# A recommendation tower on one core: every second macro gathers the feature of the largest one-hot table as well

## The chip, the cores and the metric

The kernel runs on one core of a Trainium2 chip, in one launch. The metric is device time in microseconds (us), the median of several runs. PE is TensorE's matmul side, DVE is VectorE, ACT is ScalarE, POOL is GpSimd and SP is SyncE, which here only issues transfers.

## What is computed

For each of 2048 samples, 27 embedding rows of 128 numbers are looked up, one from each table; all 351 dot products of two different rows are formed; these and 16 dense inputs go through a network of 512, 256 and 1 outputs. Ten tables have 1000 rows, eight have 1250, eight have 12500 and one has 125000.

```python
e = jnp.stack([tbl_0[ids[:, 0]], ..., tbl_26[ids[:, 26]]], axis=1)   # 2048 x 27 x 128
dot = jnp.einsum('bnd,bmd->bnm', e, e)
z = dot.reshape(2048, 27 * 27)[:, idx]                               # the 351 pairs i < j
h = jnp.concatenate([z, dense_ctx], axis=1)
h = jnp.maximum(h @ W_top1 + b_top1, 0.0)
h = jnp.maximum(h @ W_top2 + b_top2, 0.0)
y = h @ W_top3
```

## The kernel before

**Tiles.** The batch is cut into 8 macros of 256 samples, each of two tiles of 128; macro m has tiles 2m and 2m+1. The 27 features are split once: 16 are gathered, and the 11 of the smallest tables (ten of 1000 rows, one of 1250) are looked up with one-hot matrices. The table of 1250 rows comes last, k = 10; it is the largest of the one-hot tables.

**Gathered features.** GpSimd issues one indirect DMA for each feature of each tile (L260), 128 rows of 512 bytes, four to a group. A group fills one of seven `rows` buffers (RING, L70) and waits until the group seven earlier has been transposed (L256). TensorE's `turn_rows(t)` (L276) transposes a tile's four groups into PSUM banks with four matmuls each, and ScalarE's `copy_turned` (L468) copies each bank into `emb`.

**One-hot features.** Groups 0 to 4 are two tables each, group 5 is the table of 1250 rows alone. At the start each table is loaded from HBM by SP (`load_table`, L178), rounded by ScalarE (`round_table`, cast at L463) and its rest is made by VectorE (`make_rest`, L587), so that a high and a low part stay in SBUF. The loads pass through four staging places (STAGE, L87): three in `emb[2]` and one in `byj`. For each macro and group SP brings the ids, copied to all partitions (`load_ids`, L186), ScalarE shifts them (`shift_ids`, L484), VectorE compares them (`make_hot`, L600) into one of four `hot` buffers, one unit at a time, and TensorE's `look_up(m, g)` (L286, matmuls L302 and L304) multiplies: 4 units of 8 matmuls for a pair of tables, 5 units of 4 matmuls for group 5. `copy_looked_up` (L488) copies the bank to `emb`. `look(m, g)` below means such a look-up, `hot(m, g)` its one-hots, and `turn(t)` the transposes of a tile.

**Banks.** Transposes and look-ups share four PSUM banks in the order of `bank_uses` (L91); each use waits until the use four earlier has been copied out.

**Pairs and network.** `products(t)` (L310) makes the dot products of a tile with 128 small matmuls, spread over the units of look-ups. VectorE transposes the blocks (`turn_blocks`) and packs the pairs of a macro with seven copies (`pack_pairs`, L626). `turn_feats` (L327 for its matmuls), `layer1` (L332), `layer2` (L338) and `layer3` (L377) run one to two macros behind; `copy_y` (L660) takes layer3's result.

**Order.** It is written out by hand, one list for each engine. TensorE, for macro m: turn(2m), look(m,4), look(m,5), layer3(m-2), look(m+1,0) with the first half of products(2m), turn_feats(m-1), look(m+1,1) with the second half, layer1(m-1), turn(2m+1), layer2(m-1), look(m+1,2), look(m+1,3) with products(2m+1). Before macro 0 stand look(0,0) to look(0,3). VectorE's macro (L672) makes hot(m,4) to its end, hot(m,5), pack_pairs(m-1), then hot(m+1,0) with copy_y(m-2) in between. A one-hot stays in its order behind whatever stands ahead of it there. In the last macro, layer1(6) carries products(14), the last group of tile 15 is turned late, and the network runs on halves.

SP's list at the start is: ids and tables by turns, the ids of macro 1's group 0, the weights (1.2 MB), and then the ids of each macro.

## Time and profile before

| | us |
|---|---|
| median of 3 runs | 383.27 |
| lowest, highest | 382.91, 385.34 |
| the profiled execution | 382.3 |
| its span | 380.5 |
| busy: PE, DVE, POOL, ACT | 346.1, 259.2, 252.6, 159.3 |

The profile is of one execution; its span runs from the first instruction to the last, and 1.8 us of that execution's time lie outside it. Busy time leaves out the issuing of an instruction. Instructions overlap on PE, so the start of one to the start of the next is the better measure there. Starts in a timeline are in us from the span's start. A wait in brackets stands behind the instruction that waited, with what released it.

### The profile page before, as it was taken

To read this page: it belongs to the slowest core of one execution; us is meant where nothing else is said; L and a number is where in the kernel's file an instruction comes from. 1 tells how busy PE (TensorE), PEld (TensorE's weight loads), DVE (VectorE), ACT (ScalarE), POOL (GpSimd) and SP (SyncE) were. 2 spreads that over 40 slices of the span, in tenths; PEclk is the share of its full clock that TensorE was granted. 3 is DMA by queue.
4 is the path that set the end of the run, shared out by engine and by line. 5 is a ranking of instruction groups with operands and counts; after the bars stand their busy time and mean duration, and the time that the engine had idled before them with its cause. 6 is when DMAs were issued, how large, how long until landed. Compare 5 with 4: busy or idle time off the path is not lost.

```text
span 380.5 us, 13757 instructions
## 1 busy us (share of the span) xinstructions
PE 346.1 (91%) x6222; PEld 315.3 (83%) x6222; DVE 259.2 (68%) x334; ACT 159.3 (42%) x302; POOL 252.6 (66%) x266
## 2 busy tenths in 40 slices
PE   0585699999999999999999999999999999999996
PEld 0574598998899898998899898997999898997785
DVE  3794688889638991879729892779828993673231
ACT  3655644362345333362354425353353525331311
POOL 3888877777777777777777774777657775772000
PEclk9999699999999999999999999999999999999999
DMA  8999844334233442344223431343314331120000
GB/s 184 256 246 231 220 106 102 111 80 113 64 82 87 108 99 51 94 103 107 74 63 103 106 93 43 81 107 94 88 39 112 103 93 54 54 58 23 3 3 2
DMA packets 18494, 36.52 MB, mean 96 GB/s; under 512 B 5676, under 2 KB 7477, under 8 KB 18436
## 3 DMA queue, kind: packets, MB, share of 16 engines
q1 hardware_dynamic: 9844, 18.59, 19.6%
q0 software_dynamic: 8192, 16.79, 17.8%
q8 instruction: 49, 0.80, 0.9%
q10 hardware_dynamic: 400, 0.26, 0.3%
q14 instruction: 9, 0.07, 0.1%
HBM read 35.61 MB, written 0.01 MB: 94 GB/s over the span
## 4 chain that ended last, share of the span: by engine, by line
PE 82%; DVE 7%; DMA 7%; ACT 2%; issue 2%; SPq 1%; ACTq 0%
PE look L302 22%; PE look L304 19%; PE prod L319 13%; PE mlp L332 11%; PE look L282 7%; PE mlp L338 7%; DMA byj<-in_tbl 5%; DVE hot L600 3%; DMA emb<-in_tbl 2%; PE mlp L327 2%; DVE feats L646 1%; DVE table_lo L587 1%; ACT table_hi L463 1%; PE look L332 1%; PE look L338 1%
## 5 line engine op out<-in xcount | busy, mean ns | idle before, releaser
L260 POOL DMA_INDIRECT rows<-in_tbl,index x256 | 251.6, 983 | 92.0 <-issue 76.0
L600 DVE TENSOR_SCALAR hot<-shifted 125x1056 fp32r<-125x1056 f32 (+3 forms) x200 | 207.3, 1074 | 76.6 <-PE look L304 70.3
L302 PE MATMUL look<-hot,table_hi 125*128 125x256 f32 x720 | 182.4, 293 | 22.8 <-DVE table_lo L587 17.2
L304 PE MATMUL look<-hot,table_lo 125*128 125x256 f32 x720 | 174.1, 282 | 0.0
L302 PEld LDWEIGHTS look<-hot,table_hi 125*128 125x128 f32 x720 | 137.6, 191 | 28.7 <-issue 12.9
L304 PEld LDWEIGHTS look<-hot,table_lo 125*128 125x128 f32 x720 | 137.8, 191 | 0.2
L484 ACT ACTIVATE shifted<-id_rows,shifts 125x512 f32<-125x512 int32 (+1 forms) x96 | 61.0, 685 | 69.1 <-DVE hot L600 67.2
L493 ACT COPY emb<-look 128x256 f32<-128x256 f32 (+1 forms) x96 | 35.3, 457 | 67.2 <-PE look L304 48.8
L319 PEld LDWEIGHTS prod<-emb 128*26 128x26 f32 x4096 | 43.4, 103 | 12.8 <-issue 1.7
L319 PE MATMUL prod<-emb 128*26 128x26 f32 x4096 | 53.2, 191 | 0.8 <-issue 0.3
L332 PE MATMUL mlp<-feats_t,w_sb 128*128 128x256 f32 (+3 forms) x192 | 42.8, 373 | 1.4 <-DVE feats_t L608 0.7
L468 ACT COPY emb<-look 128x512 f32<-128x512 f32 x64 | 37.5, 687 | 5.6 <-PE look L282 5.6
L332 PEld LDWEIGHTS mlp<-feats_t,w_sb 128*128 128x128 f32 (+1 forms) x192 | 34.0, 189 | 6.3 <-DVE feats_t L608 0.9
L282 PE MATMUL look<-ident,rows 128*128 128x128 f32 x256 | 32.6, 278 | 5.9 <-ACT emb L493 5.9
L282 PEld LDWEIGHTS look<-ident,rows 128*128 128x128 f32 x256 | 28.5, 142 | 8.1 <-ACT emb L493 7.1
L622 DVE STREAM_TRANSPOSE byj<-prod 128x832 f32<-128x832 f32 x16 | 16.7, 1043 | 20.9 <-PE prod L319 20.9
L338 PE MATMUL mlp<-h,w_sb 128*128 128x256 f32 (+1 forms) x128 | 27.4, 367 | 0.0
L338 PEld LDWEIGHTS mlp<-h,w_sb 128*128 128x128 f32 x128 | 22.6, 190 | 3.0 <-ACT h L517 0.4
L501 ACT ACTIVATE h<-mlp 128x512 f32<-128x512 f32 x14 | 8.4, 597 | 28.3 <-PE mlp L332 28.3
L587 DVE TENSOR_TENSOR table_lo<-emb,table_hi 125x1024 fp32r<-125x1024 f32 x8 | 9.7, 1222 | 5.6 <-ACT table_hi L463 5.6
L511 ACT ACTIVATE h<-mlp,b_sb 128x256 f32<-128x256 f32 x14 | 5.9, 472 | 17.2 <-PE mlp L338 17.2
L463 ACT CAST table_hi<-emb 125x1024 fp32r<-125x1024 f32 x8 | 8.4, 1048 | 10.4 <-DMA emb<-in_tbl 10.4
(44 smaller groups left out, 69.2 us busy)
## 6 DMA issues: line engine op xcount, KB each, us to landing
id_rows<-in_ids_t SPq DMA_DIRECT2D x40, 256.0 KB
rows<-in_tbl,index POOLq DMA_INDIRECT x256
emb<-in_tbl SPq DMA_DIRECT2D x8, 448.0 KB
...
```

What stands on the lines that cost most here:

```text
L260: nc.gpsimd.indirect_dma_start(out=rows[r][:, i * DIM:(i + 1) * DIM], out_offset=None, in_=tables[f], in_offset=bass.IndirectOffsetOnAxis( ...
L282: done = nc.tensor.transpose(bank[:, i * P:(i + 1) * P], rows[r][:, i * DIM:(i + 1) * DIM], ident[:, :])
L302: nc.tensor.matmul(half, table_hi[k + i][0:ROWS_P, c, :], seen, start=(c == 0 and i == 0), stop=False, skip_group_check=True)
L304: last = nc.tensor.matmul(half, table_lo[k + i][0:ROWS_P, c, :], seen, start=False, stop=(c == CHUNKS[k] - 1), skip_group_check=True)
L319: last = nc.tensor.matmul(bank[BLOCK * s:BLOCK * s + NJ, :, q % QB], e[:, q, s, 0:NJ], e[:, q, s, 1:FEATURES], start=True, stop=True, tile ...
L332: done = nc.tensor.matmul(bank[:, at:at + hi - lo], w1_sb[0:k, c, n * P:(n + 1) * P], feats_t[0:k, c, lo:hi], start=(c == 0), stop=(c == K ...
L338: done = nc.tensor.matmul(bank[:, at:at + hi - lo], w2_sb[:, c, n * P:(n + 1) * P], h1[:, c, lo:hi], start=(c == 0), stop=(c == N1 - 1))
L468: nc.scalar.copy(emb[t % SLOTS][:, :, :, g * GROUP:(g + 1) * GROUP].rearrange("p q s f -> p s q f"), look[use_of["turn", t, g] % BANKS][:, ...
L484: done = nc.scalar.activation(shifted[use % 2][0:ROWS_P, lo:hi, 0:PIECE], ids, ACT.Identity, bias=shifts[CHUNKS[k]][0:ROWS_P, part:part + 1])
L493: done = nc.scalar.copy(emb[(2 * m + h) % SLOTS][:, :, :, NG + k:NG + k + n].rearrange("p q s f -> p s q f"), bank[:, :, h * P:(h + 1) * P ...
L600: nc.vector.tensor_scalar(hot[x % HOTS][0:ROWS_P, 0:pieces * PIECE].rearrange("p (a b) -> p a b", b=PIECE), shifted[use % 2][0:ROWS_P, 0:p ...
L622: nc.vector.transpose(byj[:, t % 2, :, :], prod[:, :, 0:NJ * QB].rearrange("p b (j q) -> p j b q", q=QB)).then_inc(blocks_turned, 1)
```

## The change

Macros 1, 3, 5 and 7 (GATHER_ALL) gather the feature of the table of 1250 rows as well. Their tiles get a fifth group with one gather (`row_groups`), one more transpose and one more copy to `emb`; look(m,5), its ids, shifts and one-hots go from these macros. There are 264 gathers in place of 256 and 72 groups in place of 64, and RING stays at 7. Bank uses, counts of units and looks are now looked up in tables (`look_no`, `turn_no`, `first_unit`).

At the start, tables arrive at seven places: the four of before (emb[2] three times, byj) and `h1`, `w1_sb` and `w2_sb`. look(0,4) moves ahead of turn(0), so five look-ups stand before macro 0. The weights are loaded after all tables have been split, behind the ids of macro 1. Table 10 is rounded on ScalarE behind the copies of turn(0), and its rest is made on VectorE at the start of macro 0.

In VectorE's macro pack_pairs(m-1) moves behind the four units of hot(m+1,0), and copy_y(m-2) stands between them; in the last macro copy_y stands ahead of pack_pairs.

```diff
+GATHER_ALL = (1, 3, 5, 7)
...
+def row_groups(t):
+    ng = FEATURES - N_ONE_HOT
+    return [(f, GROUP) for f in range(0, ng, GROUP)] + [(FEATURES - 1, 1)] * (t // 2 in GATHER_ALL)
...
-    RING = 2 * TG - 1
+    RING = 7
...
-    STAGE = [k % 4 for k in range(NO - 1)] + [3]
-    STAGE_USE = [STAGE[:k].count(STAGE[k]) for k in range(NO)]
-    bank_uses = [("look", 0, g) for g in range(4)]
+    EARLY = NGR - 1
+    looks = [(m, g) for m in range(MACROS) for g in range(NGR) if g < EARLY or m not in GATHER_ALL]
...
-        bank_uses += [("turn", 2 * m, g) for g in range(TG)] + [("look", m, 4), ("look", m, 5)]
-        bank_uses += [("look", m + 1, g) for g in (0, 1) if m < LAST]
-        bank_uses += [("turn", 2 * m + 1, g) for g in range(TG)]
-        bank_uses += [("look", m + 1, g) for g in (2, 3) if m < LAST]
+        for h in range(2):
+            bank_uses += [("turn", 2 * m + h, g) for g in range(len(row_groups(2 * m + h)))]
+            after = [(m, 4)] * (m > 0) + [(m, 5), (m + 1, 0), (m + 1, 1)] if h == 0 else [(m + 1, 2), (m + 1, 3)]
+            bank_uses += [("look", *x) for x in after if x in look_no]
...
+        places = [emb[2][:, :, :, :].rearrange("p q s f -> p (q s f)")[:, i * 1024:(i + 1) * 1024] for i in range(3)]
+        places += [byj[:, :, :, :].rearrange("p h j i -> p (h j i)"), h1[:, :, :].rearrange("p n b -> p (n b)"),
+                   w1_sb[:, :, :].rearrange("p c n -> p (c n)"), w2_sb[:, :, :].rearrange("p c n -> p (c n)")]
+        PLACE = [0, 1, 2, 3, 4, 5, 6, 0, 4, 6, 5]
+        coming = [places[PLACE[k]][0:ROWS_P, 0:CHUNKS[k] * DIM].rearrange("p (c d) -> p c d", c=CHUNKS[k])
+                  for k in range(NO)]
...
         def _(sp):
             def load_table(k):
-                if STAGE_USE[k] > 0:
-                    before = max(x for x in range(k) if STAGE[x] == STAGE[k])
-                    sp.wait_ge(lo_made, before + 1)
+                if PLACE[k] in PLACE[:k]:
+                    sp.wait_ge(lo_made, PLACE.index(PLACE[k]) + 1)
...
-            load_ids(0, 0)
-            load_table(0)
-            load_table(1)
-            load_ids(0, 1)
-            load_table(2)
-            load_table(3)
-            for k in range(4, NO):
-                if k in (4, 6, 8, 9):
-                    load_ids(0, {4: 2, 6: 3, 8: 4, 9: 5}[k])
-                load_table(k)
-            load_ids(1, 0)
+            for g in range(EARLY):
+                load_ids(0, g)
+                load_table(2 * g)
+                load_table(2 * g + 1)
+            load_table(NO - 1)
+            load_ids(0, EARLY)
+            for g in range(NGR):
+                load_ids(1, g)
+            sp.wait_ge(lo_made, NO)
             load_weights()
-            for m in range(1, MACROS):
+            for m in range(2, MACROS):
+                load_ids(m, 0)
...
-                if m < LAST:
-                    load_ids(m + 1, 0)
...
+            for use, (t, g) in enumerate(turns):
+                r = use % RING
+                if use >= RING:
+                    pool.wait_ge(turned_rows, use - RING + 1)
+                first, n = row_groups(t)[g]
+                for i in range(n):
+                    at = index_at[use] + i
+                    nc.gpsimd.indirect_dma_start(
+                        out=rows[r][:, i * DIM:(i + 1) * DIM], out_offset=None, in_=tables[order[first + i]],
+                        in_offset=bass.IndirectOffsetOnAxis(ap=index[:, at:at + 1], axis=0),
+                    ).then_inc(rows_in[r], 16)
...
                 turn_rows(2 * m)
-                look_up(m, 4)
-                look_up(m, 5)
+                if m > 0:
+                    look_up(m, 4)
+                if (m, 5) in look_no:
+                    look_up(m, 5)
...
-            for g in range(4):
+            for g in range(EARLY):
...
                 copy_turned(2 * m, 0, 3)
-                shift_ids(m + 1, 0)
-                copy_turned(2 * m, 3, TG)
-                copy_looked_up(m, 4)
+                if m > 0:
+                    shift_ids(m + 1, 0)
+                copy_turned(2 * m, 3)
+                if m == 0:
+                    round_table(NO - 1)
+                else:
+                    copy_looked_up(m, 4)
                 shift_ids(m + 1, 1)
-                copy_looked_up(m, 5)
+                if (m, 5) in look_no:
+                    copy_looked_up(m, 5)
...
+            shift_ids(0, 2)
+            round_table(4)
+            round_table(5)
+            copy_looked_up(0, 0)
+            shift_ids(0, 3)
+            round_table(6)
+            round_table(7)
+            copy_looked_up(0, 1)
+            shift_ids(0, 4)
+            round_table(8)
+            round_table(9)
+            copy_looked_up(0, 2)
+            shift_ids(0, 5)
+            copy_looked_up(0, 3)
+            shift_ids(1, 0)
+            copy_looked_up(0, 4)
...
-                make_hot(m, 4, 3)
-                make_hot(m, 5)
+                if m > 0:
+                    make_hot(m, 4, 3)
+                else:
+                    make_rest(NO - 1)
+                if (m, 5) in look_no:
+                    make_hot(m, 5)
+                if m < LAST:
+                    make_hot(m + 1, 0)
+                if m > 1:
+                    copy_y(m - 2)
                 if m > 0:
                     pack_pairs(m - 1, 0, 2)
                 if m == LAST:
-                    copy_y(m - 2)
                     return
-                make_hot(m + 1, 0, 0, 2)
-                if m > 1:
-                    copy_y(m - 2)
-                make_hot(m + 1, 0, 2)
                 make_hot(m + 1, 1)
...
-            for g in range(4):
+            for g in range(EARLY):
                 make_hot(0, g, 0, 2)
                 make_rest(2 * g)
                 make_rest(2 * g + 1)
                 make_hot(0, g, 2)
-            for k in range(8, NO):
-                make_rest(k)
-            make_hot(0, 4, 0, 3)
```

VectorE's list around the packing of macro 3 (one-hots of 544 columns are hot(3,5), those of 1056 columns on either side are of pairs of tables), before:

```order
L600 TENSOR_SCALAR hot2<-shifted0 125x1056
L600 TENSOR_SCALAR hot3<-shifted1 125x544
L600 TENSOR_SCALAR hot0<-shifted1 125x544
L600 TENSOR_SCALAR hot1<-shifted1 125x544
L600 TENSOR_SCALAR hot2<-shifted1 125x544
L600 TENSOR_SCALAR hot3<-shifted1 125x544
L646 COPY feats<-byj 128x2x64
L646 COPY feats<-byj 128x2x128
L646 COPY feats<-byj 128x2x48 x2
L646 COPY feats<-byj 128x2x24
L646 COPY feats<-byj 128x2x13
L646 COPY feats<-byj 128x2x26
```

VectorE's list at the same place of macro 3, now, from the last unit of hot(3,4) on:

```order
L641 TENSOR_SCALAR hot1<-shifted1 125x1056
L641 TENSOR_SCALAR hot2<-shifted0 125x1056
L641 TENSOR_SCALAR hot3<-shifted0 125x1056
L641 TENSOR_SCALAR hot0<-shifted0 125x1056
L641 TENSOR_SCALAR hot1<-shifted0 125x1056
L705 COPY y_row<-mlp1 1x256
L687 COPY feats<-byj 128x2x64
L687 COPY feats<-byj 128x2x128
L687 COPY feats<-byj 128x2x48 x2
```

The five narrow one-hots are gone, and the four one-hots of (4,0) and the copy of y stand ahead of the packing.

ScalarE's list at the start, from the cast of table 9 on (`table_hi10` is the table of 1250 rows, L493 copies look-ups, L468 copies turned rows), before:

```order
L463 CAST table_hi9<-emb2 125x1024 [waits stage_in1]
L493 COPY emb0<-look2 128x4x32x2 [waits hot_used]
L493 COPY emb1<-look2 128x4x32x2
L484 ACTIVATE shifted1<-id_rows1,shifts10 125x8x32 [waits hot_made,ids_in1]
L484 ACTIVATE shifted1<-id_rows1,shifts10 125x8x32
L463 CAST table_hi10<-byj 125x1280 [waits stage_in3]
L493 COPY emb0<-look3 128x4x32x2 [waits hot_used]
L493 COPY emb1<-look3 128x4x32x2
L468 COPY emb0<-look0 128x4x32x4 [waits turned_rows]
```

ScalarE's list at the start, from the copy of look(0,4) on, now (L519 and L494 are the copies of look-ups and of turned rows):

```order
L519 COPY emb0<-look0 128x4x32x2 [waits hot_used]
L519 COPY emb1<-look0 128x4x32x2
L494 COPY emb0<-look1 128x4x32x4 [waits turned_rows]
L494 COPY emb0<-look2 128x4x32x4 [waits turned_rows]
L494 COPY emb0<-look3 128x4x32x4 [waits turned_rows]
L494 COPY emb0<-look0 128x4x32x4 [waits turned_rows]
L488 CAST table_hi10<-w1_sb 125x1280 [waits table_in10]
```

The cast of table 10 moved from ahead of the copies of look(0,3) and of turn(0) to behind the copies of look(0,4) and of turn(0).

## Rows read from the trace of the kernel before

**Rows 1.** Page, part 1: busy us (share of the span), instructions
```profile
PE 346.1 (91%) x6222; PEld 315.3 (83%) x6222; DVE 259.2 (68%) x334; ACT 159.3 (42%) x302; POOL 252.6 (66%) x266
```

**Rows 2.** Timeline of GpSimd: start, us, engine, line, operation, [idle before]
```profile
6.55 1.10 POOL L260 DMA_INDIRECT rows<-in_tbl,index  x1 [4.97 <-DMA index<-in_index_t]
...
54.23 0.95 POOL L260 DMA_INDIRECT rows<-in_tbl,index  x1 [0.30 <-issue]
...
75.50 0.95 POOL L260 DMA_INDIRECT rows<-in_tbl,index  x1 [0.30 <-issue]
...
84.25 1.06 POOL L260 DMA_INDIRECT rows<-in_tbl,index  x1 [0.31 <-issue]
...
234.40 0.95 POOL L260 DMA_INDIRECT rows<-in_tbl,index  x1 [3.62 <-PE look L282]
...
344.19 0.95 POOL L260 DMA_INDIRECT rows<-in_tbl,index  x1 [0.30 <-issue]
```

**Rows 3.** Windows: us; busy PE, PEld, DVE, ACT, POOL; clock, DMA share, GB/s
```profile
163.55:206.86 43.31, 42.49 (x774) 38.75 (x774) 31.87 (x39) 18.32 (x36) 32.70 (x35) 1.00 0.36 89
...
293.19:336.31 43.12, 42.34 (x773) 38.86 (x774) 31.91 (x39) 18.45 (x37) 31.06 (x33) 1.00 0.29 76
...
77.14:120.29 43.15, 41.81 (x772) 38.67 (x772) 31.58 (x38) 18.31 (x36) 32.78 (x35) 1.00 0.36 89
```

**Rows 4.** Waits, whole span: us in total, times, longest us
```profile
POOL rows L260 <- PE look L282: 11.0, 6, 3.6
...
PE look L302 <- DVE hot L600: 5.0, 6, 1.2
```

**Rows 5.** DMA load, 345 to 349 us, in 40 slices of 0.1 us
```profile
DMA  0000000089700000000000000000000000000000
```

**Rows 6.** Timeline of TensorE, first look-ups of macro 3
```profile
165.21 0.36 PE L302 MATMUL look<-hot,table_hi 125*128 125x256 f32 x1
...
169.03 0.28 PE L302 MATMUL look<-hot,table_hi 125*128 125x256 f32 x1
...
171.47 0.59 PE L377 MATMUL mlp<-weighed_h,ones 128*1 128x256 f32 x2
...
172.76 0.36 PE L302 MATMUL look<-hot,table_hi 125*128 125x256 f32 x1 [0.70 <-DVE hot L600]
```

**Rows 7.** Timeline of VectorE: packing of macros 1 and 3, next one-hots
```profile
84.08 0.96 DVE L646 COPY feats<-byj 128x128 f32<-128x128 f32 x7
...
170.49 0.96 DVE L646 COPY feats<-byj 128x128 f32<-128x128 f32 x7
...
171.37 2.40 DVE L600 TENSOR_SCALAR hot<-shifted 125x1056 fp32r<-125x1056 f32 x2
```

**Rows 8.** Chain in order of time (start, us), and VectorE in the tail
```profile
51.55 0.36 PE look L302
...
344.81 0.60 PE mlp L327 x4
...
360.12 0.44 PE look L282 x4
...
343.25 1.02 DVE L646 COPY feats<-byj 128x128 f32<-128x128 f32 x7
```

**Rows 9.** Start: casts on ScalarE, and a window (columns of rows 3)
```profile
36.66 1.04 ACT L463 CAST table_hi<-emb 125x1024 fp32r<-125x1024 f32 x1 [3.54 <-DMA emb<-in_tbl]
...
40.09 1.26 ACT L463 CAST table_hi<-byj 125x1280 fp32r<-125x1280 f32 x1 [0.91 <-DMA byj<-in_tbl]
...
35.00:45.00 10.00, 3.83 (x21) 2.98 (x19) 4.85 (x6) 5.99 (x11) 7.87 (x8) 0.76 0.98 243
```

**Rows 10.** Page, part 5: busy, mean ns of one | idle before, releaser
```profile
L468 ACT COPY emb<-look 128x512 f32<-128x512 f32 x64 | 37.5, 687 | 5.6 <-PE look L282 5.6
...
L493 ACT COPY emb<-look 128x256 f32<-128x256 f32 (+1 forms) x96 | 35.3, 457 | 67.2 <-PE look L304 48.8
...
L587 DVE TENSOR_TENSOR table_lo<-emb,table_hi 125x1024 fp32r<-125x1024 f32 x8 | 9.7, 1222 | 5.6 <-ACT table_hi L463 5.6
```

114 lines of the change are left out of this document (55 added, 59 removed).

## The prediction, made before the changed kernel ran

> **What bounds the kernel now.** I read the page's busy shares first, then the macros by windows, the waits, PE and VectorE around one macro's first look-ups, GpSimd's timeline, and last the start and the tail. PE is busy 91% of the span, GpSimd 66%, VectorE 68% [rows 1]. GpSimd's share misleads: it counts 983 ns per gather and leaves out the issue time between two. Its timeline shows one gather each 1.25 us: the 32nd starts at 54.23, the 49th at 75.50, which is 21.27 / 17 = 1.251 us [rows 2]. A macro has 32 gathers, 40.0 us, and lasts 43.1 to 43.3 us on PE in the three shown of the six middle macros [rows 3]. So PE is the bound in the middle, with a second stream only 3.3 us a macro behind it: GpSimd waited for PE 11.0 us in six waits, 3.62 us of it at 234.40 [rows 2, 4]. I number gathers from 0; the last, 255, is issued at 344.19 and its packets pass at 345.8 to 346.1 (slices of 0.1 us) [rows 2, 5]. I take 2.1 us from issue to usable: 1.9 plus an assumed 0.2 for the semaphore.
>
> **One-hot side of a macro.** In macro 3 look(3,4) starts at 165.21, look(3,5) at 169.03, layer3 at 171.47, and look(4,0) only at 172.76 after 0.70 us of waiting for VectorE [rows 6]. VectorE makes the five one-hots of group 5 in DVE order before pack_pairs (7 copies, 0.96 us, from 170.49) and starts the first one-hot of (4,0) at 171.37 [rows 7]. That is the stall: PE waits for a one-hot that stands behind the packing. All such waits listed are 5.0 us in 6 [rows 4].
>
> **Macros 3 and 5 after.** Gone: look(m,5), 171.47 - 169.03 = 2.44 us of PE (20 matmuls). Gone too: the 0.70 us, because hot(m+1,0) no longer stands behind five one-hots and the packing; it waits only for its slot, freed by the first unit of look(m,4). That unit ends about 1 us into 3.82 us, the one-hot takes 1.2 us (two in 2.40 [rows 7]), so it is ready before PE needs it. Added: two lone transposes, one a tile. Sixteen take 165.21 - 163.55 = 1.66 us, 0.10 each [rows 3, 6]: 0.21. Each needs a bank, and its copy has been made four uses earlier, so I price the bank wait at 0 (at most one 0.6 us copy each, kept in the range). Sum: -2.93 us.
>
> **Macro 1** has no layer3 and a stall of 1.2 us (the largest of the six [rows 4]): -2.44 - 1.22 + 0.21 = -3.45 us.
>
> **Macros 2, 4, 6** keep look(m,5); only the packing moves behind hot(m+1,0). -0.70 us each. The packing then ends 4 x 1.2 + 0.4 + 1.0 = 6.2 us after the first of these one-hots begins, so 5.0 after PE can begin look(m+1,0). turn_feats, which needs it, stands behind that look-up, 3.8 us, and its half of the products, over 1 us. That is the cover and it is thin; if it fails the gain goes with it (bounds -0.7 to 0 each).
>
> **Macro 7 and the tail.** look(7,5) goes, but what is late next is VectorE: copy_y(5) now stands before pack_pairs(6), and it waits for layer3(5). Before, the last copies run from 343.25 to 344.27 and turn_feats starts at 344.81 [rows 8]. After, counted in the old times (turn(14) ends at 336.31 + 1.66 = 338.0 [rows 3]): layer3 at 338.0 + 3.8 = 341.8, copy_y until 342.75, packing until 343.8, turn_feats at 343.9. So 0.9 us of the 2.4, less 0.2 for two transposes: -0.7.
>
> **The start.** Until about 43 us the DMA engines are full: share 0.98 and 243 GB/s even in 35 to 45 [rows 9]. Seven places instead of four don't bring bytes sooner; the weights (1.2 MB) and a 256 KB id load that used to mix with the last tables now come after, on SP, and have until layer1(0), late in macro 1 (77.14 to 120.29 [rows 3]). So tables 8 and 9 come as before or up to 2 us earlier (cast of table 9 at 36.66 before [rows 9]). look(0,4) moves ahead of turn(0): 36.66 + 1.04 (cast) + 1.2 (rest) = 38.9 at the latest; before, it came last, behind turn(0) and the cast at 40.09. Table 10 is rounded behind the copies of turn(0) on ScalarE: 38.9 + 3.8 + 0.8 (two copies, 457 ns each less overlap) + 2.3 (four copies of at most 687 ns) + 1.26 (cast) + 1.5 (rest, 1222 ns for 1024 columns, here 1280) + 0.4 (a half-wide one-hot, a third of 1.2) [rows 9, 10] puts look(0,5) at 48.9, or 46.8 with the earlier tables, where before it was 51.55 [rows 8]. From there to turn(2) were 77.14 - 51.55 = 25.6 us. PE idles some 4 us before look(0,5). Before, PE had 3.83 us of work in 35 to 45, transposes for the most part, and the granted clock of that window was 0.76 of full, so part of it was at 1.2 GHz [rows 9]; I put 1.5 us for the same after the new idle spell. PE could thus reach turn(2) at 74 to 76 instead of 77.14.
>
> **The gather stream is what eats this.** Tile 2 now has 17 gathers, so its last is number 48, issued at 75.50 as now [rows 2], usable at 77.6. Nothing speeds the stream: the first 31 cost 47.68 us, 8.9 more than 31 x 1.251, while VectorE makes table rests and narrow one-hots; the same instructions are there after. So turn(2) ends at 77.8 instead of 77.14 + 1.66 = 78.8. From here both clocks run:
> - Tile 4: PE 77.8 + 43.15 - 3.45 = 117.5; last gather is number 81, 75.50 + 33 x 1.251 = 116.8, usable 118.9, turned 119.3. GpSimd decides. Before it was 120.29 + 1.66 = 121.9: 2.6 us saved.
> - Tile 6: 119.3 + 43.3 - 0.7 = 161.9 (gathers 160.2). 3.3 saved.
> - Tile 8: 161.9 + 43.3 - 2.9 = 202.3; number 147 is turned by 201.9. 6.2 saved.
> - Tiles 10, 12 and 14 add 0.7, 2.9, 0.7: 10.5 saved, end of turn(14) near 327.5; number 246 is usable at 325.3.
> - The tail: 0.7, so 11.2. The last gather is number 263, 344.5, usable at 346.6; PE comes to the last groups at 360.12 - 11 = 349 [rows 8]. Its slack falls from 14 us to 2.
> The ring's seven places never hold the stream in this count: a lone gather takes a whole place, but each needed turn lies more than 10 us back. Its 11 us of waits are simply used up by 8 x 1.25 = 10 us of new gathers.
> Span 380.5 - 11.2 = 369.3. The profiled execution took 382.3 with that span, so 371.1; the median shown is 383.27, 1 us above. I predict 371.6.
>
> **A rule against the change.** The gathers started beside pack_pairs show what VectorE's copies cost the stream: the one at 84.25, beside copies from 84.08, took 1.06 us against 0.95 [rows 2, 7]. The Trainium skill (SBUF — State Buffer, two separate sides) says GpSimd cannot write descriptors while VectorE runs a two-port mode operation, as fp32 copies within SBUF do. By that rule each packing would block the stream for all its 0.96 us, and now that the stream nearly binds that would be felt; by the row it is 0.1 us.
>
> **Rivals.**
> 1. The gather stream binds throughout. It needs to be some 5 us later than I count: 0.6 us a macro (packing copies blocking for their whole 0.96 us give 8 x 0.96 = 7.7), or a start excess above 8.9. Then the end is last gather usable + 20.4 us (380.5 - 360.1). With 5 to 7.7 us: span 372 to 374.7, time 374 to 376.5. For it: tiles 4 and 8 are decided within 0.5 us by it. Against: in the middle a gather is 0.95 us at almost every place.
> 2. The VectorE stall stays: hot(m+1,0) is late for its ids or its slot. Then only 4 x (2.44 - 0.21) = 8.9, of which the stream leaves 7.6: 374.8. Against: two lots of slots free early.
> 3. Slower than before: the ScalarE chain at the start (table 9, copies of turn(0), cast of table 10, all in one line). Its price is one for one once look(0,5) starts after 50.5 (turn(2) decides nothing while PE reaches it by 77.8 - 1.7 = 76.1; less 25.6); at 61.7 the gain is gone, and 65.5 is 1% slower. That needs tables 13 us late, against 40.09 for the cast of the last one before [rows 9]. At look(0,5) at 66: 387.
> 4. Better: the start excess shrinks by 3 us, so PE binds from turn(2): 2.3 + 3.45 + 3 x 0.7 + 2 x 2.93 + 0.7 = 14.4, time 368.
>
> **How the numbers follow.** Forecast 0.64 (own range 369.5 to 373.5), rival 1 0.12, rival 2 0.12, rival 3 0.03, rival 4 0.09. Range 367.5 to 376.5: from rival 4 to the end of rival 1. A measurement here tells about 1% from no change. Below 379.4 lie all but rival 3 and the far tails of 1 and 2: faster 0.93, same 0.04, slower 0.03.
>
> **What would show it.** Right: look(0,5) at 47 to 49; PE waiting for gathers before turn(2) and turn(4); GpSimd with almost no waits for PE and its last gather at 344 to 345; macros 1, 3, 5 at 38 to 41 us and 2, 4, 6 at 42.5; no VectorE wait before look(m+1,0). Wrong: a last gather after 348 (rival 1), equal waits of PE for one-hots (rival 2), turn(2) after 80 (rival 3).

## The result, and the profile after

The changed kernel took 379.46 us, the median of 12 runs (376.47 to 385.85), against 383.8 us (382.4 to 385.88, 12 runs) for the kernel before on the same chips: a ratio of 0.9872, with a 95% interval of 0.9839 to 0.9905. It is 1.3% faster. The ratio leaves out two runs of the changed kernel (382.36 and 385.85 us) that are over 1.5% above its fastest. The forecast was 371.6 us with a range up to 376.5, so the sign was right and less than half of the gain came.

The profiled execution took 377.08 us with a span of 375.3. Page of the changed kernel, part 1 (columns of [rows 1]) and TensorE's granted clock in 40 slices:
```profile
span 375.3 us, 13585 instructions
...
PE 340.5 (91%) x6150; PEld 310.7 (83%) x6150; DVE 245.1 (65%) x314; ACT 154.8 (41%) x294; POOL 260.8 (69%) x274
...
PEclk9999969999999999999999999999999999998999
```
Each engine has the work that was counted: 8 gathers more on GpSimd, 72 matmuls less on PE (4 x 20 of the look-ups, plus 8 transposes). The clock line has two dips, one at about 50 us and one at about 340, and these are two of the three places where the gain was lost. Windows of the changed kernel (columns of [rows 3]): the start, the six middle macros, the tail.
```profile
6.00:35.00 29.00, 15.98 (x113) 15.40 (x114) 20.77 (x25) 16.70 (x23) 22.59 (x19) 1.00 1.04 240
...
45.00:55.00 10.00, 5.65 (x27) 5.47 (x26) 6.60 (x9) 4.54 (x8) 7.87 (x8) 0.67 0.35 88
...
80.03:120.06 40.03, 39.97 (x759) 36.90 (x752) 28.30 (x33) 18.05 (x36) 30.28 (x33) 1.00 0.35 91
120.06:162.39 42.33, 42.29 (x781) 39.02 (x773) 31.82 (x39) 17.40 (x34) 31.96 (x35) 1.00 0.34 85
162.39:203.05 40.66, 40.40 (x761) 36.97 (x755) 28.51 (x34) 18.15 (x36) 30.90 (x33) 1.00 0.35 90
203.05:245.57 42.52, 42.43 (x773) 39.03 (x773) 31.84 (x39) 17.18 (x34) 32.32 (x34) 1.00 0.32 86
245.57:286.04 40.47, 40.42 (x763) 36.96 (x755) 28.50 (x34) 18.03 (x37) 30.70 (x32) 1.00 0.35 90
286.04:328.35 42.31, 42.26 (x780) 38.97 (x773) 31.81 (x39) 17.62 (x35) 32.09 (x34) 1.00 0.27 73
328.35:375.30 46.95, 38.91 (x730) 32.32 (x722) 11.03 (x37) 10.38 (x22) 14.27 (x15) 0.96 0.10 25
```
I cut both traces at the first transposes of turn(2) and turn(14). The start took 80.03 us instead of 77.1, **3.0 more**, where 1.0 less was forecast. The middle took 248.32 us instead of 259.2, **10.85 less**, where 9.5 was forecast. The tail took 46.95 us instead of 44.2, **2.7 more**, where 0.7 less was forecast. That is -5.2 us from one profiled execution to the other (382.3 to 377.1), against -4.3 between the medians.

Waits of the changed kernel (columns of [rows 4]):
```profile
PE look L322 <- DVE hot L641: 4.3, 1, 4.3
...
POOL rows L280 <- PE look L302: 1.8, 6, 0.3
```
The waits of PE for a one-hot behind the packing, 5.0 us in six [rows 4], are gone; the 4.3 us left are one wait in the start. GpSimd waits for PE 1.8 us instead of 11.0, and no wait of PE for gathered rows is listed.

### The profile page after: what moved, and what is told of

It is laid out like the page before. It is cut to its first block, busy times and chain, and to the rows that moved or that the text cites. A ratio compares the mean times of both kernels' runs of the same rounds, so it can differ in the third digit from the quotient of the medians.

```text
span 375.3 us, 13585 instructions
## 1 busy us (share of the span) xinstructions
PE 340.5 (91%) x6150; PEld 310.7 (83%) x6150; DVE 245.1 (65%) x314; ACT 154.8 (41%) x294; POOL 260.8 (69%) x274
## 4 chain that ended last, share of the span: by engine, by line
PE 84%; DMA 9%; ACT 3%; issue 2%; DVE 1%; SPq 1%; ACTq 0%
PE look L322 22%; PE look L324 19%; PE prod L342 13%; PE mlp L355 11%; PE look L302 8%; PE mlp L361 7%; DMA emb<-in_tbl 6%; DMA id_rows<-in_ids_t 2%; PE mlp L350 2%; PE mlp L400 1%; ACT shifted L510 1%; PE look L355 1%; SPq L207 1%; ACT table_hi L488 1%; ACT emb L494 1%
## 5 line engine op out<-in xcount | busy, mean ns | idle before, releaser
L280 POOL DMA_INDIRECT rows<-in_tbl,index x264 | 259.8, 984 | 85.5 <-issue 78.4
L641 DVE TENSOR_SCALAR hot<-shifted 125x1056 fp32r<-125x1056 f32 (+3 forms) x180 | 193.1, 1113 | 75.0 <-PE look L324 66.1
L322 PE MATMUL look<-hot,table_hi 125*128 125x256 f32 x680 | 175.6, 297 | 25.9 <-DVE table_lo L628 19.0
L324 PE MATMUL look<-hot,table_lo 125*128 125x256 f32 x680 | 168.0, 285 | 0.0
L322 PEld LDWEIGHTS look<-hot,table_hi 125*128 125x128 f32 x680 | 131.0, 193 | 31.2 <-issue 20.5
L324 PEld LDWEIGHTS look<-hot,table_lo 125*128 125x128 f32 x680 | 131.4, 193 | 0.2
L510 ACT ACTIVATE shifted<-id_rows,shifts 125x512 f32<-125x512 int32 (+1 forms) x88 | 57.4, 704 | 56.9 <-DVE hot L641 47.4
L519 ACT COPY emb<-look 128x256 f32<-128x256 f32 (+1 forms) x88 | 32.9, 460 | 77.7 <-PE look L324 59.5
L355 PE MATMUL mlp<-feats_t,w_sb 128*128 128x256 f32 (+3 forms) x192 | 43.9, 380 | 1.6 <-DVE feats_t L649 0.9
L494 ACT COPY emb<-look 128x512 f32<-128x512 f32 (+1 forms) x72 | 39.5, 659 | 5.4 <-PE look L302 5.3
L527 ACT ACTIVATE h<-mlp 128x512 f32<-128x512 f32 x14 | 8.4, 597 | 30.6 <-PE mlp L355 30.6
L628 DVE TENSOR_TENSOR table_lo<-w_sb,table_hi 125x1024 fp32r<-125x1024 f32 (+1 forms) x4 | 5.2, 1296 | 8.6 <-ACT table_hi L488 8.6
L687 DVE COPY feats<-byj 128x96 f32<-128x96 f32 (+8 forms) x63 | 8.5, 202 | 0.1
```

The lines of the kernel that those rows point to most:

```text
L280: nc.gpsimd.indirect_dma_start(out=rows[r][:, i * DIM:(i + 1) * DIM], out_offset=None, in_=tables[order[first + i]], in_offset=bass.Indire ...
L322: nc.tensor.matmul(half, table_hi[k + i][0:ROWS_P, c, :], seen, start=(c == 0 and i == 0), stop=False, skip_group_check=True)
L324: last = nc.tensor.matmul(half, table_lo[k + i][0:ROWS_P, c, :], seen, start=False, stop=(c == CHUNKS[k] - 1), skip_group_check=True)
L355: done = nc.tensor.matmul(bank[:, at:at + hi - lo], w1_sb[0:k, c, n * P:(n + 1) * P], feats_t[0:k, c, lo:hi], start=(c == 0), stop=(c == K ...
L494: nc.scalar.copy(emb[t % SLOTS][:, :, :, f:f + n].rearrange("p q s f -> p s q f"), look[use_of["turn", t, g] % BANKS][:, 0:n * P].rearrang ...
L510: done = nc.scalar.activation(shifted[use % 2][0:ROWS_P, lo:hi, 0:PIECE], ids, ACT.Identity, bias=shifts[CHUNKS[k]][0:ROWS_P, part:part + 1])
```

## The experiments

"Middle" is turn(2) to turn(14), "tail" turn(14) to the end. Ratios are to the kernel before run beside, with their 95% interval; they need not be the quotient of two medians, and where medians and ratios disagree, both are given. Turn(2), middle and tail are of one profiled execution.

**Parts alone.** e1 has the gathering of the largest one-hot table alone, with the old start and VectorE order; e2 the new start alone; e3 the packing alone, in macros 1 to 6. Each is the changed kernel with the other parts taken back (the main lines):
```diff
 e2, e3
-GATHER_ALL = (1, 3, 5, 7)
+GATHER_ALL = ()
 e1, e3: old start
-        PLACE = [0, 1, 2, 3, 4, 5, 6, 0, 4, 6, 5]
+        PLACE = [0, 1, 2, 3, 0, 1, 2, 3, 0, 1, 3]
-            for g in range(EARLY):
+            for g in range(4):
+            for k in range(8, NO):
+                make_rest(k)
+            make_hot(0, 4, 0, 3)
 e1, e2: old place of the packing
-                if m < LAST:
-                    make_hot(m + 1, 0)
-                if m > 1:
-                    copy_y(m - 2)
                 if m > 0:
                     pack_pairs(m - 1, 0, 2)
+                make_hot(m + 1, 0, 0, 2)
+                if m > 1:
+                    copy_y(m - 2)
+                make_hot(m + 1, 0, 2)
```
e1 expected: 

> The changed kernel with the start of before (four places, look(0,4) behind turn(0), weights behind the tables) and VectorE's order of before; only the gathering of the eleventh one-hot feature in macros 1, 3, 5, 7 is left of the change. Start-and-tail theory: the middle gains from the missing look(m,5) and from the stall that goes with it, some 4 x 2.4 less 0.8 for transposes, 8.5 to 11 us, so 373 to 376 against 383.8, with turn(2) at 77 to 78 as before or up to 1 later for gather 48. Rival, the gather stream binds: the last gather is usable only at 347 or later and the gain stops at 5 us or less, with TensorE waiting for rows.

e1 measured 378.87 us, ratio 0.9889 (0.9857 to 0.9921). Turn(2) 80.78, middle 251.07, tail 43.85.

e2 expected: 

> Before, with only the new start (seven places, look(0,4) ahead of turn(0), weights late, table 10 rounded behind the copies of turn(0)); no feature more is gathered and VectorE's order is that of before. Start-and-tail theory: 3 us slower than before, turn(2) at 80 instead of 77.14, TensorE at 1.2 GHz for 3 to 6 us after its idle time before look(0,5). Rival, the start costs nothing and the gather stream took the gain: within 1 us of before, turn(2) at 77 to 78.

e2 measured 386.42 us, ratio 1.0037 (0.9995 to 1.0079). Turn(2) 83.99, middle 260.07, tail 43.94.

e3 expected: 

> Before, with only the packing moved behind the four one-hots of (m+1,0) in macros 1 to 6, and the last macro as before (packing ahead of copy_y). Forecast of the record: the stall of 0.7 us (1.2 in macro 1) goes, 6 x 0.7 to 0.8 = 4 to 5 us less. Rival: the packing then comes late for turn_feats and the gain is 0 to 1 us.

e3 measured 379.74 us, ratio 0.9889 (0.9852 to 0.9926). Turn(2) 81.28, middle 255.63, tail 44.39.

Against the middle of before, 259.2, the gathering is worth 8.1 us and the packing 3.5. The forecast for the three gathering macros in this stretch was 3 x 2.23 = 6.7, or 9.3 with their waits (1.22 and twice 0.70), and for all six waits 4.7. Together they make 11.6, against 10.85 in the changed kernel, which has both: they nearly add up. The new start gains nothing: e2 is same or slower.

The starts don't add up. In e1 the middle and the tail give 8.1 + 0.4 = 8.5 us, but the timed gain is 1.11% of 384.1, 4.3 us; 4.2 us are missing, though its start is written as before. In e3, with the same old start, they give 3.5 - 0.2 = 3.3 and the time gains 4.3. (The profiled execution of e3 had a late start and took 383.1; its other three took 378.5 to 380.2. That of e1 was the fastest of its five, and its turn(2) is 3.7 us later than before.) What e1 has and e3 hasn't is the longer list of indices.

**The tail.** e4 puts the packing of the last macro ahead of copy_y(5); e7 keeps the changed order and gives PE 11 idle transposes in that wait.
```diff
 e4
+                if m == LAST:
+                    pack_pairs(m - 1, 0, 2)
+                    copy_y(m - 2)
+                    return
 e7, PE, behind layer3 of macro 7
+                if m == LAST:
+                    spare = open_bank(("turn", 2 * m + 1, 0))
+                    for _ in range(11):
+                        nc.tensor.transpose(spare[:, 0:P], ident[:, :], ident[:, :])
```
e4 expected: 

> The changed kernel, with the last macro's packing ahead of copy_y(5) again. Start-and-tail theory: TensorE's idle time before turn_feats(6) falls from 1.4 to under 0.3 us and the granted clock of the 4 us behind it stays at 1.00 instead of 0.57, so 3 us less than the changed kernel (1.5 idle, 1.5 clock). Rival, the loss in the tail comes from the issue gaps in the products of tile 15 (0.89 and 0.65 us) and not from the order: less than 1 us.

e4 measured 377.99 us, ratio 0.9869 (0.9828 to 0.9911), tail 44.26. e7 expected: 

> The changed kernel with 11 idle transposes of the identity (some 1.2 us, their result is written over) put on TensorE between layer3(5) and turn_feats(6), where it waits 1.4 us for the packing. The wait stays. Theory, a good part of the tail's loss is the 1.2 GHz stretch after that wait: the clock of 338 to 342 us goes from 0.57 to 1.00 and turn(14) to the end from 46.9 to 45.3 or less. Rival, the clock fell for another reason, or the loss is the wait alone: no change.

e7 measured 378.41 us (two runs), ratio 0.9852 (0.9794 to 0.9911), tail 43.9. In the changed kernel VectorE and then PE in the tail read:
```profile
334.94 0.41 DVE L705 COPY y_row<-mlp 1x256 f32<-1x256 f32 x1 [3.97 <-PE mlp L400]
335.28 0.96 DVE L687 COPY feats<-byj 128x128 f32<-128x128 f32 x7
```
```profile
334.31 0.59 PE L400 MATMUL mlp<-weighed_h,ones 128*1 128x256 f32 x2
336.30 0.87 PE L350 MATMUL mlp<-ident,feats 128*128 128x128 f32 x6 [1.39 <-DVE feats L687]
338.07 2.58 PE L355 MATMUL mlp<-feats_t,w_sb 128*128 128x256 f32 x6 [0.89 <-DVE feats_t L649]
```
The packing waits 3.97 us behind copy_y for layer3, then PE waits 1.39 us and 0.89. The six matmuls of layer1 take 2.58 us, and the granted clock falls to 0.57 in 338 to 342. With the 11 transposes of e7 the wait is filled, the same six take 1.56 us and the clock stays at 1.00:
```profile
342.31 1.56 PE L355 MATMUL mlp<-feats_t,w_sb 128*128 128x256 f32 x6 [0.89 <-DVE feats_t L653]
```
```profile
338.00:342.00 4.00, 3.38 (x25) 2.35 (x23) 2.06 (x10) 0.79 (x2) 3.08 (x4) 1.00 0.17 47
```
Layer1 to turn(15) is 8.87 us there and 10.38 in the changed kernel: 1.5 us of clock. The wait itself, turn(14) to layer1, is 9.7 us in both.

Cut at turn(15), the tail falls into two parts:

| us | before | changed | e4 | e7 |
|---|---|---|---|---|
| turn(14) to turn(15) | 18.9 | 20.1 | 17.4 | 18.6 |
| turn(15) to the end | 25.35 | 26.8 | 26.8 | 25.4 |

The order cost 2.7 us ahead of turn(15) (the changed kernel against e4), 1.5 of them through the clock. So this part is 1.2 us longer than before, although look(7,5) is gone. Behind turn(15) the changed kernel and e4 are 1.5 us longer than before and e7. That isn't the order. The products of tile 15 stand still twice in both, with nothing to wait for (0.89 and 0.65 us, in e4 0.62 and 0.92), and in the kernel before and in e7 no such gap is over 0.28:
```profile
358.72 0.41 PE L342 MATMUL prod<-emb 128*26 128x26 f32 x31 [0.89 <-issue]
```
What makes these gaps isn't shown. With the 1.2 us they make up the 2.7. The timed runs don't confirm the price of the order: e4 is 1.5 us below the changed kernel by the medians and the same by the ratios (0.9869 and 0.9872), where 3 us were expected; e7 is the same by both.

**The start.** e8 puts 34 idle transposes ahead of look(0,5). e5 takes e4 and moves the cast of table 10 to right behind copy look(0,2), and the shift of ids(1,0) to between the copies of turn(0). e6 is e1 with the new packing (old start, tail as in e4). e12 is e5 with the last three tables in the places that come free first.
```diff
 e8, PE, behind turn(0)
+                if m == 0:
+                    spare = open_bank(("look", 0, 5))
+                    for _ in range(34):
+                        nc.tensor.transpose(spare[:, 0:P], ident[:, :], ident[:, :])
 e5, ScalarE (beside e4)
             copy_looked_up(0, 2)
+            round_table(NO - 1)
             shift_ids(0, 5)
             copy_looked_up(0, 3)
-            shift_ids(1, 0)
 e12 (beside e5)
-        PLACE = [0, 1, 2, 3, 4, 5, 6, 0, 4, 6, 5]
+        PLACE = [0, 1, 2, 3, 4, 5, 6, 0, 1, 2, 3]
```
e8 expected: 

> The changed kernel with 34 idle transposes of the identity (3.8 us, written over) on TensorE between turn(0) and look(0,5), where it waits 4.3 us for the one-hots of (0,5). Theory, the wait costs 2.6 us more through the clock behind it: the clock of 45 to 55 us goes from 0.67 to 0.95 or more and look(0,5) to turn(2) from 30.5 to about 28 us. Rival, VectorE's one-hots set the pace there (1.17 us each) and the clock costs nothing: the same 30.5.

e8 measured 378.50 us (two runs), ratio 0.9855 (0.9795 to 0.9915), no difference from the changed kernel (0.9872). e5 expected: 

> The changed kernel with the last macro's packing ahead of copy_y(5) and another order on ScalarE at the start: table 10 is rounded right after the copies of look(0,2), ahead of the shift of the ids of (0,5), and the ids of (1,0) are shifted between the copies of turn(0). Theory, TensorE's 4.3 us before look(0,5) and the 1.2 GHz stretch after it come from ScalarE's order: the idle time falls under 1.5 us, the clock of 45 to 55 us rises from 0.67 to 0.9 or more, turn(2) starts 3 to 5 us earlier than at 80, so 374 to 375. Rival, the tables' arrival bounds the start: turn(2) moves by less than 1.5 us. If turn(2) can start before 76, rows of gather 48 become the bound there.

e5 measured 374.84 us, ratio 0.9734 (0.9656 to 0.9812), below the interval of e4. The time is the one expected, the trace is not: in the profiled execution (376.40) the wait ahead of look(0,5) is gone, but look(0,4) waited 3.80 us and ran at the lower clock until 47.2, and turn(2) came at 81.33, not 3 to 5 us earlier. Where the time was gained isn't shown. e6 expected: 

> The gathered feature and the packing moved, with the start of before and the last macro's packing ahead of copy_y(5). If the new start costs time, this is 2 to 3 us faster than the changed kernel with the same tail (377 to 378 in its timed runs), so 375. If the start's arrival times only vary from run to run and both starts are worth the same, it is within 1 us of it. turn(2) to turn(14) 248 us in both cases.

e6 measured 376.36 us, ratio 0.9803 (0.9753 to 0.9853); turn(2) 81.91, middle 249.17, tail 43.72. e12 expected: 

> The variant with table 10 rounded early and tables 8, 9 and 10 at places freed by tables 1, 2 and 3 and not by 4, 6 and 5. Theory, table 9's load is issued only at 30.4 because its place waits for the rest of table 6, and TensorE then idles 2.5 to 5 us before look(0,4) and falls to 1.2 GHz: now table 9 is cast near 35 instead of 37 to 38.4, the idle time is under 2 us, and the time 1 to 3 us less than with the later places (374.8), so 372 to 374. Rival, the transfer rate alone sets the arrival: within 1 us of it.

e12 measured 375.26 us, ratio 0.9754 (0.9676 to 0.9833): no difference from e5. Its casts of tables 8, 9 and 10 began at 35.43, 38.37 and 42.16, those of e5 at 33.97, 38.40 and 40.73, so free places didn't bring bytes sooner, as the forecast had it.

The chain that binds the start of the changed kernel, on ScalarE, VectorE and PE:
```profile
36.99 1.04 ACT L488 CAST table_hi<-w_sb 125x1024 fp32r<-125x1024 f32 x1 [1.47 <-DMA w_sb<-in_tbl]
37.94 0.78 ACT L519 COPY emb<-look 128x256 f32<-128x256 f32 x2
40.80 0.91 ACT L510 ACTIVATE shifted<-id_rows,shifts 125x256 f32<-125x256 int32 x2 [2.08 <-DMA id_rows<-in_ids_t]
...
42.19 1.33 ACT L510 ACTIVATE shifted<-id_rows,shifts 125x512 f32<-125x512 int32 x2
43.50 0.79 ACT L519 COPY emb<-look 128x256 f32<-128x256 f32 x2
44.17 2.27 ACT L494 COPY emb<-look 128x512 f32<-128x512 f32 x4
46.23 1.32 ACT L488 CAST table_hi<-w_sb 125x1280 fp32r<-125x1280 f32 x1
```
```profile
47.58 1.49 DVE L628 TENSOR_TENSOR table_lo<-w_sb,table_hi 125x1280 fp32r<-125x1280 f32 x1 [7.06 <-ACT table_hi L488]
48.99 1.48 DVE L641 TENSOR_SCALAR hot<-shifted 125x512 fp32r<-125x512 f32 x4
```
```profile
43.30 1.91 PE L302 MATMUL look<-ident,rows 128*128 128x128 f32 x16
49.56 0.55 PE L322 MATMUL look<-hot,table_hi 125*128 125x256 f32 x1 [4.35 <-DVE hot L641]
...
50.12 0.41 PE L322 MATMUL look<-hot,table_hi 125*128 125x256 f32 x1
50.34 0.41 PE L324 MATMUL look<-hot,table_lo 125*128 125x256 f32 x1
```
Ids (0,5), now behind all tables in the queue, hold ScalarE for 2.08 us; the shift of ids(1,0), two lots of copies and then the cast follow in one line. VectorE stands idle 7.06 us and PE 4.35. PE then comes back on the lower of its two clocks, 1.2 GHz: matmuls start 0.213 us apart until 55.0, where those at 2.4 GHz start 0.118 apart; the granted clock of 45 to 55 is 0.67. In e8 look(0,5) itself began late, at 54.80, but warm:
```profile
54.80 0.36 PE L322 MATMUL look<-hot,table_hi 125*128 125x256 f32 x1 [0.65 <-DVE hot L645]
```
and turn(2) came 28.1 us later (82.93), against 30.5 in the changed kernel (80.03 - 49.56), 30.4 in e4 and 30.6 in e7, which have its start: the clock costs 2.4 us there. In the kernel before this stretch took 28.1.

**Was the old start luck, or is something else moved?** e9 is the kernel before once more. e10, e13 and e14 are the kernel before with the index tile grown, and nothing else: the change widens this tile from 256 to 264 columns of 4 bytes, so every tile that is made behind it in SBUF starts 32 bytes further. In e10 the array in HBM is 264 wide too; in e13 only the tile is; in e14 the array is 264 wide and the tile 272 (64 bytes further).
```diff
 e10
-        index = sb("index", [P, TILES * NG], i32)
+        index = sb("index", [P, TILES * NG + 8], i32)
+    index_t = np.concatenate([index_t, index_t[:, 0:8]], axis=1)
 e13
-        index = sb("index", [P, TILES * NG], i32)
+        index = sb("index", [P, TILES * NG + 8], i32)
-            act.dma_start(index[:, :], index_t).then_inc(index_in, 16)
+            act.dma_start(index[:, 0:TILES * NG], index_t).then_inc(index_in, 16)
 e14: as e10, but
+        index = sb("index", [P, TILES * NG + 16], i32)
+            act.dma_start(index[:, 0:TILES * NG + 8], index_t).then_inc(index_in, 16)
```
e9 expected: 

> The kernel before once more, unchanged, for a second profile. If the profile on which the prediction was built had an early start by luck, turn(2) starts 1 to 4 us later than 77.07 here, the casts of tables 8 and 9 come later in step with lower GB/s in 6 to 35 us, and turn(2) to turn(14) and the tail stay at 259.2 and 44.3 us. If starts are the same from run to run, turn(2) is within 0.5 us of 77.07, and the later starts of all variants are made by the change.

e9 measured 383.77 us, ratio 1.0033 (0.9989 to 1.0076), turn(2) 77.34, middle 260.4. e10 expected: 

> The kernel before with eight columns more in the index array (264, as the changed kernel has; they aren't used). If the placing of the arrays or the odd row length makes the later starts of all kernels that gather more, turn(2) comes 3 us later than in the kernel before and the time rises by 2 to 4 us. If not, both are the same within the noise.

e10 measured 389.85 us, ratio 1.0185 (1.0122 to 1.0247), turn(2) 81.91, middle 261.91. e13 expected: 

> The kernel before with only the SBUF tile of the indices eight columns wider (264 of 4 bytes; 256 are loaded, from an array of 256), so that every SBUF tile behind it stands 32 bytes further on. If where the tiles stand in SBUF makes the loss of the wide index (6 us: turn(2) at 81.9 and not 77.3, 224 GB/s in 25 to 35 us, each macro 0.2 us longer), this is as slow: 389 to 390. If it is the array in HBM, this is as fast as before: 383 to 384.5.

e13 measured 389.24 us, ratio 1.0117 (1.0084 to 1.015), turn(2) 83.38, middle 261.70. e14 expected: 

> The kernel before with an index array of 264 columns in HBM, all loaded, and an SBUF tile of 272 columns, so that the tiles behind it stand 64 bytes further on. If the array in HBM (its row of 1056 bytes, or the places of the arrays behind it) makes the loss, 389 to 390. If it is the 32 bytes in SBUF, 383 to 384.5.

e14 measured 387.37 us, ratio 1.0094 (1.0058 to 1.013), turn(2) 78.28, middle 261.60. The cast of the last table and the window of the first transfers, in e9 (the first two) and in e13:
```profile
39.71 1.26 ACT L463 CAST table_hi<-byj 125x1280 fp32r<-125x1280 f32 x1
```
```profile
6.00:35.00 29.00, 19.38 (x124) 18.81 (x125) 21.17 (x25) 17.04 (x23) 23.39 (x18) 0.94 1.04 252
```
```profile
45.98 1.26 ACT L463 CAST table_hi<-byj 125x1280 fp32r<-125x1280 f32 x1 [0.33 <-DMA byj<-in_tbl]
```
```profile
6.00:35.00 29.00, 18.04 (x99) 17.45 (x100) 19.39 (x23) 16.07 (x22) 22.49 (x20) 0.88 1.05 231
```
The DMA engines are equally full, share 1.04 and 1.05, and move 252 GB/s in the one and 231 in the other. So e13, which loads and computes just what before does, is 1.2% slower by where its tiles lie: all its four runs (388.3 to 391.6) lie above all eleven of before beside them (383.3 to 385.8). Its last table comes 6 us later, and so does turn(2), in a profiled execution that was the slowest of the four; the medians are 4.9 us apart. The array in HBM isn't needed for it. e14 fits neither of its two forecasts: its start is nearly that of before, and it is still 0.9% slower, by the 64 bytes or by its array.

One profiled start is one sample. The same start as in the changed kernel reached turn(2) at 80.03, 79.99 (e4) and 83.91 (e7), and with 64 bytes at 78.74 (e15) and 81.48 (e17). The start of before reached it at 77.07, 77.34 (e9) and 81.28 (e3) in the old place, and at 80.78 to 83.38 with 32 bytes (e1, e6, e10, e13). Within one chip the picture is clearer: of e9 to e12, and of e13 to e16, those with 32 bytes have 231 to 233 GB/s in 6 to 35 us and the others 243 to 254. On two other chips it isn't there: e2 and e3 in the old place have 233 and 239, e17 and e18 at 64 bytes 237 and 236.

**Undoing it in the changed kernel.** e15 gives the changed kernel's index tile 8 more columns (272: 64 bytes further than before). e17 is e4 with that; e18 is e17 with the start of before; e16 is e12 with it.
```diff
-        index = sb("index", [P, columns], i32)
+        index = sb("index", [P, columns + 8], i32)
-            act.dma_start(index[:, :], index_t).then_inc(index_in, 16)
+            act.dma_start(index[:, 0:columns], index_t).then_inc(index_in, 16)
```
e15 expected: 

> The changed kernel as it is, with the SBUF tile of the indices at 272 columns instead of 264 (264 are loaded), so that all tiles behind it stand 64 and not 32 bytes further on than before. If the 32 bytes are the missing part, the start gets its 240 to 250 GB/s back, turn(2) comes 3 to 4.5 us earlier, and the time falls from 379.5 by 4 to 6 us to 373.5 to 375.5. If not, it stays at 378.5 to 380.5, and the later start belongs to the new order of the start.

e15 measured 376.40 us, ratio 0.9802 (0.9758 to 0.9845), turn(2) 78.74, middle 247.85, tail 45.31. Of the 4 to 6 us expected 3.1 came, and turn(2) is 1.3 us earlier, not 3 to 4.5. e17 expected: 

> The changed kernel with the padded index tile and the last macro's packing ahead of copy_y(5). With run 15 (376.4) it prices the tail by itself: the traces say 2.7 us for turn(14) to the end (46.9 against 44.3), so 373.5 to 375; if the timed runs confirm only the 1.5 us of runs 4 and 0, 375.

e17 measured 376.73 us, ratio 0.9804 (0.9737 to 0.987), turn(2) 81.48, tail 43.48: the time of e15, with 1.8 us less in the tail and 2.7 more in the start. e18 expected: 

> As run 17, but with the start of before (four places, look(0,4) behind turn(0)). If the new start's order costs time by itself, this is 1 to 3 us faster than run 17 (turn(2) at 77 to 78 and not 78.7). If only the 32 bytes made the start late, both are within 1 us.

e18 measured 374.20 us, ratio 0.9762 (0.9714 to 0.981), turn(2) 80.6 and not 77 to 78, middle 248.07, tail 43.43. e16 expected: 

> The best variant so far (table 10 rounded early, early places, packing ahead of copy_y in the last macro; 375.3) with the same padding of the index tile. If the 32 bytes cost 3 to 6 us here too: 369 to 372, and if TensorE then reaches turn(2) before 76, rows of gather 48 bound it there, which limits the gain to 2 us. If not: 375.

e16 measured **373.06 us**, ratio 0.9724 (0.9679 to 0.9769): faster than both kernels. Turn(2) 76.04, middle 248.93, tail 44.13, profiled execution 370.87. Its start on ScalarE and PE, and the window:
```profile
40.34 1.27 ACT L488 CAST table_hi<-byj 125x1280 fp32r<-125x1280 f32 x1 [1.27 <-DMA byj<-in_tbl]
```
```profile
48.88 0.36 PE L322 MATMUL look<-hot,table_hi 125*128 125x256 f32 x1 [0.96 <-DVE hot L638]
```
```profile
45.00:55.00 10.00, 8.93 (x186) 8.24 (x185) 7.95 (x8) 6.08 (x12) 7.56 (x9) 1.00 0.44 114
```
The cast of table 10 is done 6 us sooner than in the changed kernel, look(0,5) doesn't wait, look(1,0) waits 0.96 us, and the clock stays at 1.00, through a wait of 2.98 us ahead of look(0,4) too.

Four pairs price the pad: e15 against the changed kernel, e17 against e4, e18 against e6 and e16 against e12. It gains 3.1, 1.3, 2.2 and 2.2 us by the medians and 0.7, 0.65, 0.4 and 0.3% by the ratios. All have one sign, and in each pair the intervals overlap. No run has the changed kernel with its tiles in the old place.

**Where the gathers would bind.** e11 is e5 with all of macros 1 to 7 gathering.
```diff
-GATHER_ALL = (1, 3, 5, 7)
+GATHER_ALL = (1, 2, 3, 4, 5, 6, 7)
```
e11 expected: 

> As the variant with table 10 rounded early, but macros 1 to 7 all gather the eleventh feature: 270 gathers, look(m,5) only in macro 0. TensorE saves 2.4 to 2.9 us in each of macros 2, 4, 6 too. If the gather stream is the bound near here, as the record counts it, each such macro lasts 34 x 1.251 = 42.5 us, TensorE waits for rows, the last gather starts near 6.6 + 8.9 + 269 x 1.251 = 352 and the time is 374 to 377, no better than with four macros. If the stream isn't the bound, it falls by 6 to 8 us more, to 367 to 369.

e11 measured 377.84 us, ratio 0.9864 (0.9806 to 0.9923): 3 us slower than e5, with three look-ups less. Its index tile has 270 columns, so its tiles lie elsewhere again (56 bytes further than before), and its start is the earliest of all, turn(2) at 72.68; the middle alone shows the loss, 258.9 us against 249.0 in e5. Its waits, its macros 1 and 2 by windows, and gather 48 with the transpose that waited for it:
```profile
PE look L302 <- DMA rows<-in_tbl,index: 11.3, 13, 2.3
```
```profile
72.68:114.59 41.91, 39.71 (x759) 36.54 (x753) 28.24 (x33) 17.16 (x34) 31.58 (x34) 1.00 0.34 86
114.59:159.74 45.15, 42.20 (x761) 38.41 (x755) 28.79 (x34) 17.41 (x35) 34.45 (x36) 0.96 0.32 84
```
```profile
74.34 0.94 POOL L280 DMA_INDIRECT rows<-in_tbl,index  x1 [0.30 <-PE look L302]
```
```profile
76.98 0.30 PE L302 MATMUL look<-ident,rows 128*128 128x128 f32 x1 [0.66 <-DMA rows<-in_tbl,index]
```
With 34 gathers (42.5 us at 1.25) in every macro, GpSimd is the bound and PE waits for it 13 times. From the start of a gather to the transpose that waited for it these waits show 2.55 to 2.74 us; the forecast had taken 2.1.

## Why the prediction was partly right

The profiled execution was forecast at 371.1 us and took 377.08. Of these 6.0 us the start is 4.0 and the tail 3.4, and the middle gave 1.4 back.

**Middle: mechanism and size right.** Macros 1, 3 and 5 were forecast at 38 to 41 us and took 40.0, 40.7 and 40.5; macros 2, 4 and 6 were forecast at 42.5 and took 42.3 to 42.5. In macro 3, layer3 now starts at 168.34 and look(4,0) at 168.86 with no wait, where before there were 0.70 us [rows 6]. The terms for PE add up to 11.4 us (3.45 + 3 x 0.7 + 2 x 2.93); 10.85 came. e1 (-8.1, of 6.7 to 9.3) and e3 (-3.5, of 4.7) part them by edit.

**The gather stream: right in its pace, wrong as the bound.** "The gather stream is what eats this" missed. The 32nd gather came at 52.88 instead of 54.23 [rows 2], number 48 began at 74.14 and was usable near 76.7 (with the 2.6 us of e11), and PE came to its transpose only at 81.83. The stream had 5 us in hand there and 3.3 at turn(14), and PE gained the whole of each macro: 10.85 instead of 9.5. The last gather came at 345.95 (forecast 344.5):
```profile
345.95 0.95 POOL L280 DMA_INDIRECT rows<-in_tbl,index  x1 [0.30 <-issue]
```
e11 shows how near the bound is: 34 gathers in every macro are too many. The price of 0.1 us for a gather beside the packing, from the one row at 84.25 [rows 2], was too low. In the changed kernel the six that met a packing in the macros 2 to 7 took 1.22 to 1.77 us, such as
```profile
170.75 1.77 POOL L280 DMA_INDIRECT rows<-in_tbl,index  x1 [0.30 <-issue]
```
beside the packing at 171.03 (0.96 us): 0.27 to 0.82 more than the usual 0.95. This bears out in part what the Trainium skill (SBUF — State Buffer, two separate sides) says, that GpSimd cannot write descriptors while VectorE runs an fp32 copy within SBUF in its two-port mode: one gather lost 0.82 us of a packing's 0.96, the other five 0.27 to 0.46. It cost no time here, as the stream was not the bound.

**Start: three steps failed.** The forecast had PE at turn(2) by 48.9 + 25.6 + 1.5 = 76.0 at the latest, and it came at 80.03. First, a row was misread, and this is 2.5 of the 4.0 us. "Before it was 51.55" [rows 8] is look(1,0), not look(0,5). From 43.62 to 51.2 the trace of before holds 52 matmuls, the 32 of look(0,4) and the 20 of look(0,5), whose first is
```profile
48.95 0.28 PE L302 MATMUL look<-hot,table_hi 125*128 125x256 f32 x1
```
So 28.1 us lay from there to turn(2), not 25.6. By the right row the forecast's own chain puts PE at turn(2) at 75 to 77.1, and with the cold spell's 1.5 us at up to 78.6, with the gathers (77.6) or behind them: that PE had time in hand rested on the misreading. Second, the cold spell cost 2.4 us (e8), not 1.5. Third, look(0,5) came at 49.56, 0.7 after the latest time forecast, because look(0,4) began at 39.41 and not by 38.9: table 9 was cast 0.3 us later than before, and its rest took the other 0.2. The ids (0,5), put behind the tables, were not in the sum at all, and ScalarE waited 2.08 us for them, but this cost next to nothing: the copy of look(0,4) stands behind them and began at 43.50, and look(0,4) itself ended at 43.46. In e15, where the ids came earlier, the same copy waited 0.83 us for PE. Rival 3, the ScalarE chain, had the right place, and its sign, turn(2) after 80, was just met; its price began at 50.5 by the misread row, and really at about 48.

Whether the new order of the start costs time against the old one isn't settled: it is slower by 2.5 us (e17 against e18) and 1.6 (e4 against e6) in the medians, each time with overlapping intervals, and its turn(2) comes 0.9 us later in the one pair and 1.9 us earlier in the other. The order of e5 gains 3.1 us against e4 (0.9734 against 0.9869).

**A hidden edit was priced at nothing.** The wider index tile stood in the diff and had no term. In the kernel before it costs 1.2% by itself (e13) and 1.9% with the longer array (e10), 4.5 to 7 us, mostly in the start; in e1 4.2 us are missing; and a pad to 64 bytes gives the changed kernel 1.3 to 3.1 us back. How much of its start it took is open. Table 9, through which the tables bind the new start, was cast at 36.99 in the changed kernel, and with the pad at 35.51 in e15 and at 37.23 in e17. What rule lies behind it stays open as well: e14, also at 64 bytes, has the rate and nearly the start of before, but macros 0.2 us longer than e9 and 0.4 longer than the first profile; and over all kernels the rates of 6 to 35 us overlap (233 to 252 GB/s in the old place, 226 to 240 at 32 bytes, 236 to 254 at 56 and 64), so the rate shows a tendency and not all of the effect.

**Tail: the term of -0.7 missed.** The step "copy_y until 342.75, packing until 343.8" was nearly right: turn_feats began 8.0 us after turn(14), where before it was 8.5. What had no term is what followed. Behind PE's wait of 1.39 us for the packing the clock fell (1.5 us by e7), and the products of tile 15 stood still for 1.5 us that nothing in the trace explains and that e7 doesn't have. In the traces the tail is 2.7 us longer than before in place of 0.7 shorter. In the timed pairs the order costs 1.5 us or nothing by e4 and nothing by e17 against e15, so its price in the median is not settled.
